# Gates read back from DRAM in four expert layers, one pass over the tokens, and attention on compact tiles

## The chip, the cores and the metric

The kernel runs on one core of a Trainium2 chip. The metric is the device time of one execution in microseconds (us), lower is better. The engines are named as the profile names them: PE multiplies matrices (PEld loads its weights), DVE is VectorE, ACT is ScalarE, POOL is GpSimd, and SP issues most DMAs.

## The reference

An audio tower of four layers works on 2048 tokens of 128 channels, chosen at the start from a longer input. Each layer is a token mixer followed by a mixture of experts; both are added to the stream. The mixers of layers 0, 1 and 3 are recurrences that the change leaves alone. What the change touches computes this:

```
# layer 0: 64 experts of width 64, the best 8 of a token's 4 best groups; at most 256 assignments an expert
y = sum_e gate[t,e] * (silu(x W1[e]) * (x W3[e])) W2[e]          # sigmoid gates, rescaled; 0 past the capacity
# layer 1: 16 experts of width 512, best 4.   layer 2: 8 experts, best 1
out = sum_e gate[t,e] * (relu(x W1[e] + b1[e]) W2[e] + b2[e])
# layer 3: 8 experts of width 256, best 2
g, u = x Wgu[e] + b;  out = sum_e gate[t,e] * ((u + 1) * g * sigmoid(1.702 g) Wd[e] + bd[e])
# layer 2's mixer: 8 heads of 16, softmax within sequences of 32 tokens
scores = Q K^T / 4;  y = softmax(scores) V W_o + x;  out = layernorm(y) * gamma + beta
```

All experts are computed for all tokens, and the gate (zero where an expert isn't chosen) multiplies the result.

## The kernel before

`build` (L2640) lays the layers out one after the other: for layer n a mixer `tn`, then the experts in stages `mnn` (normalise), `mnr` (route), `mnx` (experts) and `mna` (adding the result, turned back, to the stream H). Tokens stand as four groups of 512 (GROUP). In the expert stages channels are on the partitions and tokens along the row, so that a matmul is 128x512.

`route_softmax` (L178, layers 1 to 3) and `route_grouped` (L797, layer 0) make gates with tokens on the partitions. `split_gates` (L273 to L280) cuts them into three bf16 parts, PE turns them (L228, L870), and ACT copies the result to `gateT`, three parts under each other, and, except in layer 0, to `gateF` in float32 (L269, L270, L881).

An expert's gate has to be multiplied with all 128 channels, so one row must stand on 128 partitions. PE does this: a matmul of a constant selector with `gateT` (bf16, 96x512) into the PSUM tile `pg` (L457 and L689).

`product` (L307) multiplies in float32 precision from float32r parts: both operands are split into a high and a low part, and three matmuls (L310 to L312) are summed. The weights are loaded by SP into `W` and split by POOL into `WR` (L336, L340).

`relu_experts` (L397) is written out: for each expert, group of tokens and quarter of the width PE has a first product to `ph`; ACT makes the relu and its high part and DVE the low part `HS` (L546); the second product sums to `py`. ACT copies the gate from `pg` to `GS` once per expert and group, and DVE multiplies and adds up.

`gated_experts` (L580) runs layers 0 and 3 in loops over units (a unit is 128 of the inner channels: two experts in layer 0, half an expert in layer 3). It goes over the tokens in two halves, for which all weights are loaded and split again. A step is one unit and one group: PE makes `pg`, `pa` and `pb`; ACT bends `pa` to `S` (L739); DVE multiplies with `pb` (L773, or two operations with biases) and then with `pg` to `HF` (L781). In layer 3 a plain float32 matmul (L699) sums `W` x `HF` to `acc`. In layer 0 ACT makes the high part of HF (L745) and DVE the low part `HS` (L786), and a product of three matmuls sums to `acc`. After each half ACT copies `acc` to `OT`. Then `add_turned` (L155) turns OT with PE and DVE adds it to H (L174).

`attend` (L1166) loops over 16 tiles of 128 tokens. PE makes the queries of each head with a masked 128x128 weight (L1267), so that the scores of a tile are 128x128 for each of 8 heads (L1274), of which the four 32x32 blocks on the diagonal are used. DVE takes these out, one operation for each of the four sequences, makes the softmax and writes the four blocks back to a zeroed 128x128 tile (L1350 and L1367). PE turns it, multiplies it with the values (L1286), turns the result and multiplies it with W_o (L1298).

Of the kernel before, what the change touches and what calls it, by code (L numbers as in the profile page):

```python
# [13 lines left out]
F32 = mybir.dt.float32  # L14
# [7 lines left out]
P = 128  # L22
# [155 lines left out]
def route_softmax(nc, name, XT, XR, ident, iota, w_router, b_router, E, K, gateT, gateF, weights, bias):  # L178
# [5 lines left out]
    with Stage(nc, name) as st:  # L184
# [8 lines left out]
        gates = st.sb("gates", [P, TILES, P])  # L193
        part16 = st.sb("part16", [P, TILES, E], BF16)
        rest = st.sb("rest", [P, TILES, E])
# [9 lines left out]
        turned_ready = st.sem("turned_ready")  # L205
        chain = st.sem("chain")
        with nc.Block() as block:
            @block.sync
            def _(sp):
                sp.dma_start(wr[:, :], w_router[:, :]).then_inc(loaded, 16)  # L210
                sp.dma_start(br[:, :], b_router.partition_broadcast(P)).then_inc(loaded, 16)
                weights.start_loads(sp)

# [6 lines left out]
            def _(pe):  # L220
# [5 lines left out]
                for g in range(GROUPS):  # L226
                    for t in range(GT):
                        mm = pe.transpose(turned[:, g, t * P:(t + 1) * P], gates[:, g * GT + t, :], ident[:, :])  # L228
                    mm.then_inc(turned_ready, 1)

            @block.vector
            def _(dve):
# [20 lines left out]
                for k in range(K):  # L253
# [3 lines left out]
                    link(nc.vector.tensor_tensor(gates[:, :, 96:96 + E], gates[:, :, 96:96 + E], picked[:, :, :], ALU.add))  # L257
                split_gates(nc, link, gates[:, :, 96:96 + E], [gates[:, :, 32 * i:32 * i + E] for i in range(3)],
                            part16[:, :, :], rest[:, :, :]).then_inc(gates_ready, 1)

            @block.scalar
            def _(act):
# [3 lines left out]
                for g in range(GROUPS):  # L266
                    act.wait_ge(turned_ready, g + 1)
                    s = slice(g * GROUP, (g + 1) * GROUP)
                    nc.scalar.activation(gateT[:, s], turned[0:96, g, :], ACT.Copy)  # L269
                    nc.scalar.activation(gateF[:, s], turned[96:96 + E, g, :], ACT.Copy)  # L270


def split_gates(nc, link, value, parts, part16, rest):  # L273

    link(nc.vector.tensor_copy(part16, value))
    link(nc.vector.tensor_copy(parts[0], part16))
    link(nc.vector.tensor_tensor(rest, value, part16, ALU.subtract))
    link(nc.vector.tensor_copy(part16, rest))
    link(nc.vector.tensor_copy(parts[1], part16))
    return nc.vector.tensor_tensor(parts[2], rest, part16, ALU.subtract)  # L280
# [115 lines left out]

def relu_experts(nc, name, XR, OT, gateT, gateF, selector, weights, b2, E):  # L397

# [7 lines left out]
    with Stage(nc, name) as st:  # L406
# [3 lines left out]
        GS = st.sb("GS", [P, 2, GROUP])  # L410
# [3 lines left out]
        pg = [st.ps(f"pg{i}", [P, GROUP]) for i in range(2)]  # L414
# [4 lines left out]
        gate_made = st.sem("gate_made")  # L419
        gate_read = st.sem("gate_read")  # L420
# [16 lines left out]
        with nc.Block() as block:  # L437
            @block.sync
            def _(sp):
                sp.dma_start(B2[:, :], b2[:, :]).then_inc(bias_loaded, 16)  # L440
                for e in range(RAW - 1, E):
                    if e >= RAW:
                        sp.wait_ge(relu_ready, (e - RAW + 1) * G * C)
                        sp.wait_ge(w_split, e - RAW + 1)
                    weights.load(sp, e)

            @block.tensor
            def _(pe):
                def first(s):
                    e, g, c = place(s)  # L450
                    q = s // C
                    if c == 0:
                        if g == 0:
                            pe.wait_ge(w_split, e + 1)
                        if q >= 2:
                            pe.wait_ge(gate_read, q - 1)
                        pe.matmul(pg[q % 2][:, :], selector[:, e, :], gateT[:, tokens(g)], start=True,  # L457
                                  stop=True).then_inc(gate_made, 1)
# [30 lines left out]
            def _(act):  # L489
                a = nc.scalar  # L490

                def gate(q):
                    act.wait_ge(gate_made, q + 1)
                    if q >= 2:
                        act.wait_ge(gated, q - 1)
                    a.activation(GS[:, q % 2, :], pg[q % 2][:, :], ACT.Copy).then_inc(gate_read, 1)

# [25 lines left out]
                for s in range(STEPS + 1):  # L523
                    if s < STEPS:
                        relu(s)
                        if s % C == 1:
                            gate(s // C)
# [6 lines left out]
            def _(dve):  # L534
# [14 lines left out]
                def gate(q):  # L549
                    dve.wait_ge(summed, (q + 1) * C)  # L550
                    dve.wait_ge(gate_read, q + 1)
                    v.tensor_tensor(GY[:, q % 2, :], GS[:, q % 2, :], py[q % 2][:, :], ALU.mult).then_inc(gated, 1)

# [25 lines left out]

def gated_experts(nc, name, XR, OT, gateT, gateF, selector, sel_at, weights, b2, sections, quick):  # L580

    N = 16  # L590
    B = 4
    TURNS = N // B
    G = HALF // GROUP
    STEPS = B * G
    LAG = 2
    W, WR, BX = weights.W, weights.WR, weights.BX
    with Stage(nc, name) as st:
        if quick:
            B2 = st.sb("B2", [8, P])
            T1 = st.sb("T1", [P, GROUP])  # L600
        else:
            zeros = st.sb("zeros", [96, P], BF16)
        S = st.sb("S", [P, 2, GROUP])
        T2 = st.sb("T2", [P, 2, GROUP])
        HF = st.sb("HF", [P, 2, GROUP])
        HS = st.sb("HS", [P, 2, 2, GROUP], F32R)
        acc = st.ps("acc", [P, G, GROUP])
        pa = [st.ps(f"pa{i}", [P, GROUP]) for i in range(2)]
        pb = [st.ps(f"pb{i}", [P, GROUP]) for i in range(2)]
        pg = [st.ps(f"pg{i}", [P, GROUP]) for i in range(2)]  # L610
        opened = st.sem("opened")
# [2214 lines left out]
```

## Time and profile before

| | us |
|---|---|
| median of 3 runs | 3541.78 |
| lowest, highest | 3541.46, 3542.61 |
| profiled execution | 3536.09 |
| its span | 3534.3 |
| mean granted clock | 0.884 of full speed |
| m0x, from its first matmul to its last | 1352.3 to 1683.3 |
| m1x | 2260.1 to 2648.0 |
| t2x, its loop | 2680.9 to 2807.8 |
| m2x | 2866.6 to 3062.7 |
| m3x | 3352.4 to 3524.6 |

Times of the trace are microseconds from the start of the span. PE's matmuls are pipelined, and their ends are modelled, so what a matmul costs is read from the start of the next one. "x2" at the end of a timeline row is the number of instructions in it; a float32 matmul of 512 columns is two of them. The releaser in brackets is what ended the idle time before.

### The profile page before, as it was taken

The page shows a single profiled execution, that of the slowest core. Times are in us where ns is not written, and L with a number is a line of the kernel's source. Part 1 is how long each engine was busy: PE and PEld are TensorE (multiplying, and loading weights), DVE is VectorE, ACT ScalarE, POOL GpSimd, SP SyncE. Part 2 cuts the span into 40 slices and gives each one's busy share as a digit, 9 for nine tenths or more (in the row PEclk, how much of TensorE's full clock was granted, in tenths as well). Part 3 has the DMA queues.
Part 4 walks back from the last instruction along what each step waited for, and adds up shares of the span by engine and source line. Part 5 has one row for each costly group of instructions (what it writes and reads, how often), then busy time and mean ns, then how long its engine had stood idle before and what let it go on. Part 6 is the DMA issues. An engine that isn't in the chain of part 4 may idle for free. (4 is left out here: it accounts for less than half of the span.)

```text
span 3534.3 us, 33370 instructions
## 1 busy us (share of the span) xinstructions
PE 2676.8 (76%) x9719; PEld 1618.9 (46%) x9719; DVE 2605.6 (74%) x3856; ACT 1452.0 (41%) x2279; POOL 1345.2 (38%) x864
## 2 busy tenths in 40 slices
PE   0677677667767837999479885699997779868499
PEld 0223233322323325666338464477776657523355
DVE  5599799579979967878375566588875658659477
ACT  0544444254354313444243432477763257420222
POOL 1199499439939922444216142100000010024132
PEclk9799799879979968999689898699998879879699
DMA  4055054034424301110000000000000000000011
GB/s 123 17 125 113 13 132 107 18 57 113 87 54 111 93 13 32 39 38 27 28 6 0 19 6 4 31 25 19 25 1 10 0 30 19 4 12 12 10 36 39
DMA packets 83027, 145.59 MB, mean 41 GB/s; under 512 B 11584, under 2 KB 29968, under 8 KB 82544
## 3 DMA queue, kind: packets, MB, share of 16 engines
q1 hardware_dynamic: 82384, 143.00, 16.5%
q0 software_dynamic: 512, 1.05, 0.1%
q8 instruction: 57, 0.93, 0.1%
q14 instruction: 74, 0.61, 0.1%
HBM read 141.92 MB, written 2.10 MB: 41 GB/s over the span
## 5 line engine op out<-in xcount | busy, mean ns | idle before, releaser
L546 DVE TENSOR_TENSOR m1x_HS<-m1x_R,m1x_HS 128x512 fp32r<-128x512 f32 x256 | 177.1, 692 | 91.4 <-ACT m1x_HS L512 85.3
L1010 POOL TENSOR_TENSOR g_H<-g_H,t2x_GB 128x2048 f32<-128x2048 f32 x1 | 4.5, 4497 | 575.1 <-SPq L978 575.1
L505 ACT ACTIVATE m1x_R<-m1x_ph,m1s_W 128x512 f32<-128x512 f32 x256 | 176.8, 690 | 102.5 <-PE m1x_ph L312 100.8
L1576 POOL TENSOR_TENSOR t3xs_QH<-t3xs_HS,t3xa_Q 128x1536 f32<-128x1536 f32 x16 | 62.1, 3879 | 365.0 <-DVE t3xs_HS L1562 365.0
L1928 PE MATMUL t0x1fs_acc<-t0x1fs_HC,g_ident 128*128 128x512 f32 x256 | 134.6, 658 | 37.9 <-POOL t0x1fs_HC L2009 37.8
L1928 PE MATMUL t0x0fs_acc<-t0x0fs_HC,g_ident 128*128 128x512 f32 x256 | 133.8, 653 | 38.6 <-POOL t0x0fs_HC L2009 38.4
L1928 PE MATMUL t0x1bs_acc<-t0x1bs_HC,g_ident 128*128 128x512 f32 x256 | 131.9, 646 | 36.5 <-POOL t0x1bs_HC L2009 36.4
L1928 PE MATMUL t0x0bs_acc<-t0x0bs_HC,g_ident 128*128 128x512 f32 x256 | 130.8, 641 | 37.5 <-POOL t0x0bs_HC L2009 37.4
L2009 POOL TENSOR_TENSOR t0x0fs_HC<-t0x0fs_HS,t0x0fs_CB 128x1024 f32<-128x1024 f32 x64 | 150.8, 2445 | 4.8 <-DMA t0x0fs_CB<-t0x0f_bc_rows 3.7
L2009 POOL TENSOR_TENSOR t0x0bs_HC<-t0x0bs_HS,t0x0bs_CB 128x1024 f32<-128x1024 f32 x64 | 149.1, 2360 | 8.8 <-DMA t0x0bs_CB<-t0x0b_bc_rows 3.8
L2009 POOL TENSOR_TENSOR t0x1bs_HC<-t0x1bs_HS,t0x1bs_CB 128x1024 f32<-128x1024 f32 x64 | 149.2, 2361 | 8.4 <-DMA t0x1bs_CB<-t0x1b_bc_rows 3.7
L2009 POOL TENSOR_TENSOR t0x1fs_HC<-t0x1fs_HS,t0x1fs_CB 128x1024 f32<-128x1024 f32 x64 | 148.7, 2351 | 4.9 <-DMA t0x1fs_CB<-t0x1f_bc_rows 3.6
L739 ACT ACTIVATE m0x_S<-m0x_pa 128x512 f32<-128x512 f32 x128 | 76.6, 598 | 176.5 <-PE m0x_pa L312 176.5
L336 POOL TENSOR_TENSOR m0s_WR<-m0s_W,m0s_ZERO 128x384 fp32r<-128x384 f32 x64 | 64.7, 1012 | 216.0 <-PE m0x_acc L312 215.8
L773 DVE TENSOR_TENSOR m0x_T<-m0x_S,m0x_pb 128x512 f32<-128x512 f32 x128 | 88.1, 688 | 58.8 <-PE m0x_pb L312 55.0
L546 DVE TENSOR_TENSOR m2x_HS<-m2x_R,m2x_HS 128x512 fp32r<-128x512 f32 x128 | 88.5, 692 | 56.0 <-ACT m2x_HS L512 53.0
L310 PE MATMUL m1x_ph<-m1s_XR,m1s_WR 128*128 128x512 f32 x256 | 114.0, 445 | 0.0
L505 ACT ACTIVATE m2x_R<-m2x_ph,m2s_W 128x512 f32<-128x512 f32 x128 | 88.3, 690 | 51.9 <-PE m2x_ph L312 51.1
L310 PE MATMUL m1x_py<-m1x_HS,m1s_WR 128*128 128x512 f32 x256 | 107.0, 418 | 1.8 <-DVE m1x_HS L546 1.0
L312 PE MATMUL m1x_ph<-m1s_XR,m1s_WR 128*128 128x512 f32 x256 | 102.2, 399 | 0.0
L311 PE MATMUL m1x_ph<-m1s_XR,m1s_WR 128*128 128x512 f32 x256 | 101.9, 398 | 0.0
L786 DVE TENSOR_TENSOR m0x_HS<-m0x_HF,m0x_HS 128x512 fp32r<-128x512 f32 x128 | 101.6, 795 | 0.1
(932 smaller groups left out, 8276.8 us busy)
## 6 DMA issues: line engine op xcount, KB each, us to landing
t0x0fs_CB<-t0x0f_bc_rows SPq DMA_DIRECT2D x32, 512.0 KB, 6.4
t0x0bs_CB<-t0x0b_bc_rows SPq DMA_DIRECT2D x32, 512.0 KB, 6.5
t0x1fs_CB<-t0x1f_bc_rows SPq DMA_DIRECT2D x32, 512.0 KB, 6.4
t0x1bs_CB<-t0x1b_bc_rows SPq DMA_DIRECT2D x32, 512.0 KB, 6.9
m0s_W<-in_L_units SPq DMA_DIRECT2D x64, 192.0 KB, 2.4
m1s_W<-in_L_w SPq DMA_DIRECT2D x16, 514.0 KB, 3.6
m3s_W<-in_L_units SPq DMA_DIRECT2D x32, 193.0 KB, 2.4
t0x0fs_BB<-t0x0f_bc_rows SPq DMA_DIRECT2D x21, 256.0 KB, 3.6
```

What stands on the lines that cost most here:

```text
L310: pe.matmul(out, lhsT[0], rhs[0], start=start, stop=False, skip_group_check=True)
L311: pe.matmul(out, lhsT[1], rhs[0], start=False, stop=False, skip_group_check=True)
L312: return pe.matmul(out, lhsT[0], rhs[1], start=False, stop=stop, skip_group_check=True)
L336: pool.tensor_tensor(self.WR[:, j, 0, :], self.W[:, j, 0:self.cut], self.ZERO[:, :], ALU.add).then_inc(self.rounded, 1)
L505: a.activation(R[:, s % 4, :], ph[s % 4][:, :], ACT.Relu, bias=W[:, e % RAW, weights.cut + c:weights.cut + c + 1]).then_inc(relu_ready, 1)
L546: v.tensor_tensor(HS[:, s % 4, 1, :], R[:, s % 4, :], HS[:, s % 4, 0, :].bitcast(F32), ALU.subtract).then_inc(low_made, 1)
L739: nc.scalar.activation(S[:, k % 2, :], pa[k % 2][:, :], ACT.Silu).then_inc(s_ready, 1)
L773: nc.vector.tensor_tensor(T2[:, k % 2, :], S[:, k % 2, :], pb[k % 2][:, :], ALU.mult).then_inc(t2_ready, 1)
L786: nc.vector.tensor_tensor(HS[:, k % 2, 1, :], HF[:, k % 2, :], HS[:, k % 2, 0, :].bitcast(F32), ALU.subtract).then_inc(low_made, 1)
L1576: nc.gpsimd.tensor_tensor(QH[:, j % 2, 0:SPLIT], HS[:, j % 2, 0:SPLIT], Q[:, 0:SPLIT], ALU.mult).then_inc(qh_pool, 1)
L1928: mm = pe.matmul(acc[:, dh, :], ident[:, :], HC[:, m % 3, dh, :], start=False, stop=False, skip_group_check=True)
L2009: nc.gpsimd.tensor_tensor(HC[:, m % 3, :, :], HS[:, m % 5, :, :], rows, ALU.mult).then_inc(hc_made, 1)
```

## The change

**Gates.** The routes no longer cut the gates. PE turns only their E columns, ACT copies them once (`gateF`, in layer 0 `GT_rows`), and SP stores each group's piece to a DRAM tensor `gate_rows`. The expert stage waits for these stores and loads the row of an expert onto all partitions by DMA: 1 MB per expert, into 2 buffers (in layer 0 two of 512 KB per unit, each on 64 partitions, into 3 buffers). All selector matmuls and the ACT copies from `pg` are gone.

```diff
-                split_gates(nc, link, gates[:, :, 96:96 + E], [gates[:, :, 32 * i:32 * i + E] for i in range(3)],
-                            part16[:, :, :], rest[:, :, :]).then_inc(gates_ready, 1)
...
+                for g in range(GROUPS):
+                    sp.wait_ge(turned_read, g + 1)
+                    s = slice(g * GROUP, (g + 1) * GROUP)
+                    sp.dma_start(gate_rows[:, s], gateF[:, s]).then_inc(stored, 16)
...
+                sp.wait_ge(stored, 16 * GROUPS)
+                for e in range(E):
+                    if e >= 2:
+                        sp.wait_ge(gated, (e - 1) * G)
+                    sp.dma_start(GS[:, e % 2, :], gate_rows[e, :].partition_broadcast(P)).then_inc(g_loaded[e % 2], 16)
+                    w = e + RAW - 1
+                    if w < E:
+                        if w >= RAW:
+                            sp.wait_ge(relu_ready, (w - RAW + 1) * G * C)
+                            sp.wait_ge(w_split, w - RAW + 1)
+                        weights.load(sp, w)
```

**Layers 0 and 3.** `gated_experts` becomes `grouped_experts` and `quick_experts`, written out, with one pass over all four groups (four `acc` banks, two `pa`, two `pb`); weights are loaded and split once. The second product of layer 0 is one float32 matmul as in layer 3, so `HS` is gone. DVE multiplies with the gate in layer 0, POOL in layer 3. The result is copied, turned and added group by group at the end of the same stage. Of layer 0 (layer 3 has the same SP loop, with a row every second unit):

```diff
+                sp.wait_ge(stored, 16 * GROUPS)
+                for u in range(UNITS):
+                    if u >= GB:
+                        sp.wait_ge(gated, GROUPS * (u - GB + 1))
+                    for e in range(2):
+                        sp.dma_start(GS[64 * e:64 * (e + 1), u % GB, :],
+                                     gate_rows[2 * u + e, :].partition_broadcast(64)).then_inc(g_loaded[u % GB], 16)
+                    if u >= 1 and u + RAW - 1 < UNITS:
+                        sp.wait_ge(summed, GROUPS * u)
+                        weights.load(sp, u + RAW - 1, (u + RAW - 1) % RAW)
...
+                for s in range(STEPS + 2):
+                    if s < STEPS:
+                        first(s)
+                    if s >= 2:
+                        second(s - 2)
...
+                    pe.matmul(acc[g][:, :], W[:, u % RAW, 2 * P:3 * P], HF[:, s % 3, :], start=(u == 0),
+                              stop=(u == UNITS - 1), skip_group_check=True).then_inc(summed, 1)
...
+                    v.tensor_tensor(T2[:, s % 2, :], S[:, s % 2, :], pb[s % 2][:, :], ALU.mult).then_inc(t_ready, 1)
...
+                    v.tensor_tensor(HF[:, s % 3, :], T2[:, s % 2, :], GS[:, u % GB, tokens(g)], ALU.mult).then_inc(gated, 1)
```

Layer 3's gating:

```diff
+                    pool.wait_ge(t2_ready, s + 1)
+                    if s >= 3:
+                        pool.wait_ge(summed, s - 2)
+                    nc.gpsimd.tensor_tensor(HF[:, s % 3, :], T2[:, s % 2, :], GS[:, u // 2 % 2, tokens(g)],
+                                            ALU.mult).then_inc(gated, 1)
+                    if g == 2 and RAW <= u + 2 < UNITS:
+                        split(u + 2)
```

**Attention.** Eight pairs of tiles instead of 16 tiles, written out. The query weight is 128x128. POOL makes the keys of each head (KM: keys times a mask of the head's lanes, 128x2048 for a pair). The scores of a sequence are one matmul with the 32 queries as stationary and 8 x 32 masked keys as moving columns, into a quarter of PSUM's partitions, so the softmax runs on 128x512 with nothing taken out or written back. ACT repeats x four times, PE makes the values on these (a sequence's 32 tokens on each quarter), and DVE masks them to VB; the context then comes out turned, from 64-column stationaries and 32 moving columns, and goes to W_o.

```diff
+                            mm = pe.matmul(psc[i % 2][q * L:(q + 1) * L, u * NH:(u + 1) * NH, :],
+                                           QT[:, i * W + u * P + q * L:i * W + u * P + (q + 1) * L],
+                                           KM[:, i % 2, :, c], start=True, stop=True)
...
+                                mm = pe.matmul(pct[h * 64:(h + 1) * 64, u * P + q * L:u * P + (q + 1) * L],
+                                               VB[:, i * 8 + u * 4 + q, h, :],
+                                               PT[:, i % 2, u * 2 + h, q * L:(q + 1) * L], start=True, stop=True)
...
+                staggered([(values, 0), (scores, 0), (turn_probs, 1), (output, 3), (context, 2)])
...
+                staggered([(spread_x, 0), (exps, 1), (turned_probs, 2), (turned_context, 3)])
...
+                staggered([(softmax_first, 0), (values, 0), (softmax_second, 0), (output, 3)])
```

The lines are the order of PE, ACT and DVE, each piece with the number of pairs by which it lags.

## Rows read from the trace of the kernel before

**Rows 1.** Windows, m0x, m1x, t2x, m3x: us, busy (count) by engine, clock, DMA, GB/s.

```profile
1352.00:1684.00 332.00, 315.88 (x1284) 215.06 (x1283) 267.09 (x384) 146.40 (x259) 140.34 (x120) 0.99 0.12 36
2260.00:2649.00 389.00, 386.19 (x1601) 285.18 (x1600) 311.53 (x527) 281.96 (x464) 0.00 (x0) 0.99 0.06 17
2680.00:2808.00 128.00, 115.36 (x946) 110.37 (x944) 81.69 (x208) 46.70 (x82) 0.00 (x0) 0.95 0.00 0
3352.00:3525.00 173.00, 167.87 (x581) 105.89 (x580) 138.14 (x192) 49.29 (x69) 52.70 (x140) 0.96 0.12 32
```

**Rows 2.** Waits in m0x, 1360 to 1680: waiter, awaited: us, times, longest.

```profile
PEld m0x_acc L310 <- DVE m0x_HS L786: 39.8, 67, 2.1
```

**Rows 3.** Timeline of TensorE in m1x; columns: start, us, engine, line, operation.

```profile
2332.43 0.40 PE L312 MATMUL m1x_py<-m1x_HS,m1s_WR 128*128 128x512 f32 x1
2332.66 0.39 PE L457 MATMUL m1x_pg<-m1s_gateT,g_sel 96*128 96x512 bf16 x1
2332.71 0.58 PE L310 MATMUL m1x_ph<-m1s_XR,m1s_WR 128*128 128x512 f32 x1
2333.12 0.39 PE L311 MATMUL m1x_ph<-m1s_XR,m1s_WR 128*128 128x512 f32 x1
```

**Rows 4.** Timeline of TensorE in m3x.

```profile
3401.84 1.02 PE L699 MATMUL m3x_acc<-m3x_HF,m3s_W 128*128 128x512 f32 x2
3402.69 0.38 PE L689 MATMUL m3x_pg<-m3s_gateT,g_sel 96*128 96x512 bf16 x1
```

**Rows 5.** Costliest groups, of VectorE in m0x; after the bar: busy us, mean ns, idle before.

```profile
L786 DVE TENSOR_TENSOR m0x_HS<-m0x_HF,m0x_HS 128x512 fp32r<-128x512 f32 x128 | 101.6, 795 | 0.1
L773 DVE TENSOR_TENSOR m0x_T<-m0x_S,m0x_pb 128x512 f32<-128x512 f32 x128 | 88.1, 688 | 58.8 <-PE m0x_pb L312 55.0
```

**Rows 6.** Timeline of m0's route, VectorE and ScalarE.

```profile
1339.11 0.69 DVE L275 CAST m0r_part<-m0r_scores 128x1024 bf16<-128x1024 f32 x1
1343.28 1.22 DVE L280 TENSOR_TENSOR m0r_gates<-m0r_work,m0r_part 128x1024 f32<-128x1024 f32 x1
1350.11 1.09 ACT L881 ACTIVATE m0s_gateT<-m0r_turned 96x512 bf16<-96x512 f32 x2 [0.23 <-PE m0r_turned L870]
```

**Rows 7.** DMA issues; columns: count, KB each, median us to landing.

```profile
t0x0fs_BB<-t0x0f_bc_rows SPq DMA_DIRECT2D x21, 256.0 KB, 3.6
t0x0fs_CB<-t0x0f_bc_rows SPq DMA_DIRECT2D x32, 512.0 KB, 6.4
m0s_W<-in_L_units SPq DMA_DIRECT2D x64, 192.0 KB, 2.4
```

**Rows 8.** A window of t0x, 200 to 300.

```profile
200.00:300.00 100.00, 77.45 (x178) 29.50 (x178) 97.34 (x55) 44.35 (x68) 100.00 (x44) 0.95 0.47 114
```

**Rows 9.** Timeline of m3's route.

```profile
3339.36 0.23 DVE L275 CAST m3r_part<-m3r_gates 128x128 bf16<-128x128 f32 x1
3341.07 3.48 PE L228 MATMUL m3r_turned<-g_ident,m3r_gates 128*128 128x128 f32 x16 [9.39 <-DVE m3r_gates L280]
```

**Rows 10.** Timeline of m3x: the break between halves, and the tail.

```profile
3436.59 1.13 PE L699 MATMUL m3x_acc<-m3x_HF,m3s_W 128*128 128x512 f32 x2 [0.73 <-DVE m3x_HF L781]
3441.81 0.61 PE L689 MATMUL m3x_pg<-m3s_gateT,g_sel 96*128 96x512 bf16 x1
3526.68 2.48 DVE L174 TENSOR_TENSOR g_H<-g_H,m3a_turned 128x512 f32<-128x512 f32 x4 [3.31 <-PE m3a_turned L166]
```

**Rows 11.** Costliest groups, of GpSimd in t0x.

```profile
L2009 POOL TENSOR_TENSOR t0x0fs_HC<-t0x0fs_HS,t0x0fs_CB 128x1024 f32<-128x1024 f32 x64 | 150.8, 2445 | 4.8 <-DMA t0x0fs_CB<-t0x0f_bc_rows 3.7
```

**Rows 12.** Timeline of TensorE in t2x and in t1x.

```profile
2733.62 1.86 PE L1286 MATMUL t2x_pc<-t2x_V,t2x_PT 128*128 x16
2735.33 0.36 PE L1267 MATMUL t2x_pq<-g_XT,t2x_WQ 128*128 x1
1901.05 1.89 PE L2442 MATMUL t1xft_po<-t1xf_WO,t1xft_YT 128*128 128x256 f32 x8
1902.78 0.49 PE L2416 MATMUL t1xft_pyt<-g_ident,t1xft_YG 128*128 128x128 f32 x3
```

More of the change, by code:

```diff
@@ L450, in first @@
                     e, g, c = place(s)
[L451 to L458, printed above, removed]
+                    if c == 0 and g == 0:
+                        pe.wait_ge(w_split, e + 1)
                     if s >= 4:
@@ L656, in _ @@
             def _(sp):
-                if quick:
-                    sp.dma_start(B2[:, :], b2[:, :]).then_inc(opened, 16)
-                for run in runs:
-                    with sp.Fori(0 if run[0] else 1, TURNS) as i:
-                        for j in range(B):
-                            sp.wait_ge(w_split, unit(i, j, run) + 1)
-                            if quick:
-                                sp.wait_ge(summed, unit(i, j, run) * G + 2)
-                            weights.load(sp, i * B + (run[2] * N + j), j)
+                sp.dma_start(B2[:, :], b2[:, :]).then_inc(bias_loaded, 16)
@@ L695, in second @@
-                def second(i, k, run):
-                    j, g = k // G, k % G
-                    if quick:
-                        pe.wait_ge(gated, count(i, k, run) + 3)
-                        pe.matmul(acc[:, g, :], W[:, j, 2 * P:3 * P], HF[:, k % 2, :], start=False, stop=False,
-                                  skip_group_check=True).then_inc(summed, 1)
-                        return
-                    pe.wait_ge(low_made, count(i, k, run) + 3)
-                    product(pe, acc[:, g, :], [WR[:, j, n, 2 * P:3 * P] for n in range(2)],
-                            [HS[:, k % 2, n, :] for n in range(2)], False, False).then_inc(summed, 1)
@@ L741, in high @@
[L741 to L753 removed]
+                    if g == 0:
+                        act.wait_ge(bias_ready, u + 1)
@@ L793, in _, with glu @@
-                for run in runs:
-                    lagged(dve, run, 0 if quick else 1, gate, no_split if quick else low)
-def route_grouped(nc, name, XT, XR, ident, iota, earlier, w_router, b_router, gateT, weights, bias=None):
+                v = nc.vector
+                def glu(s):
+                    dve.wait_ge(s_ready, s + 1)
+                    if s >= 2:
+                        dve.wait_ge(t2_ready, s - 1)
+                    v.scalar_tensor_tensor(T1[:, s % 2, :], pa[s % 2][:, :], BX[:, s // GROUPS % RAW, 0:1],
+                                           S[:, s % 2, :], ALU.add, ALU.mult).then_inc(t1_ready, 1)
@@ L1263, in _ @@
[L1263 to L1274 removed]
+                pe.wait_ge(loaded, 128)
@@ L1300, in _ @@
-                staggered(pe, [(queries, 0), (turn_probs, 2), (turn_context, 3), (scores, 0), (output, 3), (context, 2)])
+                    if i >= 1:
+                        pe.wait_ge(o_read, i)
+                    for u in range(2):
+                        mm = pe.matmul(po[:, u, :], CT[:, i % 2, u * P:(u + 1) * P], WO[:, :], start=True, stop=True)
+                    mm.then_inc(o_made, 1)
+                staggered([(values, 0), (scores, 0), (turn_probs, 1), (output, 3), (context, 2)])
```

710 lines of the change are left out of this document (369 added, 341 removed).

## The prediction

> **What bounds the kernel now.** I read the stretches of the changed stages first, since the page's shares are means over four layers: the windows cut at m0x, m1x, t2x and m3x [rows 1] (m2x is m1x at half the length). In the three expert windows PE is busy 95 to 99% at a granted clock of 0.96 to 0.99, and the next engine, DVE, 80%. Work taken from PE there shortens the stage; work taken from ACT or GpSimd does not. The exception is a stretch in which PE is busy and still waits a little: the waits of m0x show PE's weight load held by the low part of HS (L786) 67 times, 39.8 us in all [rows 2]. In t2x PE is busy 115 of 128 us.
>
> What one PE slot costs is read from starts, since ends are modelled: a 128x512 float32r matmul holds PE for 0.23 us (2332.43 to 2332.66), a selector matmul for 0.05 and the matmul after it for 0.41, so a selector adds 0.23 [rows 3]. The plain float32 matmul of L699 holds it 0.85 (3401.84 to 3402.69) [rows 4]. Those slots are the terms below. The change's reductions are made against the profiled run (3536.1); the median of the runs shown is 5.7 above it, and I carry the difference over unchanged.
>
> **m0 (grouped experts).** Today a step has three products of three matmuls and a selector: 10 slots, 2.33; the window gives 332/128 = 2.59, the rest being the wait for HS. After: two products and one float32 matmul, 6 x 0.233 + 0.855 = 2.25. Per step DVE then has a bend of 0.69 and a gating of two SBUF inputs, at most the 0.80 of L786 [rows 5]: 1.5, under 2.25; ACT has 0.57 (146.4/259). The chain HF, high, low, product, which set today's wait, shrinks to bend, gating, product, with two steps of lag, so I take PE as the bound: 125 x 1.40 + 128 x 0.855 = 284, plus 3 to fill it. The route loses the split (1339.11 to 1344.50, 5.4) and four of eight copies (0.55 each, 2.2) [rows 6], so it ends near 1343.6 instead of 1351.2. Ahead of the first gating stand new DMAs: the store of the rows (128 KB in each of four; 2.4, by the 192 KB of m0s_W, the nearest row) and a broadcast of 1 MB. Broadcasts of 256 and 512 KB land in 3.6 and 6.4 [rows 7], and the slope between them gives 12 for 1 MB. But t0x moves 114 GB/s with its DMA engines busy 0.47 of the time [rows 8]; at 114/0.47 = 243 GB/s 1 MB takes 4.3, with the 2 or so of the smallest transfers 6.3. I take 8, nearer to the second, which is of many transfers under way. First gating near 1354.8 (1343.6 + 2.4 + 8 + 0.8), end 1354.8 + 288 = 1643 instead of 1683, tail 2 shorter (below). **-42** (-36 to -44).
>
> The later gate rows are hidden only as far as the queue lets them: on SP, the rows of unit u+1 stand behind the weights of u+3, and these wait until unit u-1 is summed (the diff's SP loop). From there to the first use are five PE steps, 11.2 us less 0.9 for gating. With D for that moment to landing, D up to 10.3 costs nothing; beyond it the unit takes (D + 7.7)/2. 1 MB at 8 plus some of a 192 KB load (2.4, rows 7) gives 8 to 10, just hidden.
>
> **m1 and m2 (ReLU experts).** Gone are 64 and 32 selectors, 0.23 each: 14.9 and 7.5. The window of m1x has 389 us, 256 steps of 6 slots with 64 selectors make 373; the selector's two PSUM buffers and ACT's copies are part of the 16 of stalls, of which I give back 3 and 1.5. The routes lose the split and the second copy of each pair: the split is 5.4 at 1024 columns [rows 6] and 1.7 at 128 (3339.36 to 3341.07) [rows 9], so 2.2 at the 256 of m1; the copies, now behind transposes that remain, give back 1.2 of their 2.2: 3.4 and 2.9. The first gate rows are needed only after the four relus, the split and py of the first group and then have the whole route's lead; SP waits for the stores with nothing urgent behind it but the next weights. Rows of expert e+1 are issued an expert (over 20 us) ahead. **-21** (-15 to -24) and **-12** (-9 to -14).
>
> **m3 (quick GELU).** Steps are PE-bound now (173 us for 64, with the half's break). After: 6 x 0.233 + 0.855 = 2.25 against 2.48; 64 x 0.23 = 15, and the break between the halves (last product 3436.59, next selector 3441.81) [rows 10] goes with 5.2 less the product of 0.85, so 4.4, and its refill some 2.5: -22. The route is 2.9 shorter, as in m2 [rows 9]. The tail, now copy, transposes and an add of 2.48 that waits 3.31 for transposes [rows 10], is done group by group behind the last products: -2. Gating goes to GpSimd. 128x1024 with two SBUF inputs takes it 2.4 in t0x [rows 11], so 128x512 some 1.2; its splits take 52.7 for 140 operations, five to a unit, so 1.9 [rows 1]. 4 x 1.2 + 1.9 = 6.7 per unit, against PE's 9.0: hidden; latency per step is 0.7 + 0.7 + 0.7 + 1.2 against two steps of 2.25. **-27** (-22 to -30). The load of a gate row is needed every second unit; D over 10.3 costs D - 10.3 seven times.
>
> **t2 (attention).** Now 128 us for 16 tiles. After, eight pairs. By the float32 prices of the trace, a 128-column pass 0.11 and a 256-column one 0.22, two passes a matmul [rows 12]: values 8 x 0.22 = 1.8, scores 8 x 0.43 = 3.4, transposes 0.45, output 0.45, context 16 x 0.22 = 3.6 (16 moving columns cost as much as 128 today, so 32 need cost no less): 9.7. If narrow stationaries (32 and 64 columns, of which the trace has no useful row) halve scores or context it is 8.0 or so. I take 8.6, between the two, as no row is nearer to either. DVE per pair is four 128x512 operations (0.69 each, rows 5), a 128x1024 mask (1.4) and 0.5: 4.7; GpSimd's masked keys, 128x2048, some 4.9 (twice rows 11); both hidden. Start as now, drain 12: 2681 + 69 + 12 = 2762 instead of 2808. **-47** (-37 to -52). Smaller weights (64 instead of 512 KB) come too early to matter, since PE waits for all eight loads.
>
> **Sum.** -42 - 21 - 12 - 27 - 47 = -149: 3536 - 149 = 3387 profiled, **3393** as a median. The bounds add to -119 and -164.
>
> **The rivals.** *Concurrent column tiles in attention* (27%). If matmuls into different quarters of PSUM's partitions overlap, four at once take the scores from 3.4 to 0.9 at best (I take 1.2), two at once the context from 3.6 to 1.8, and PE's sum is 5.7; then a ring sets the pair: scores, maximum and subtraction, mask, values, scores (1.4 + 1.4 + 1.8 + 1.2 + 0.3 = 6.1). 8 x 2.5 = 20 less than the forecast: **3373**. Against it: every 128-wide pair of matmuls in the rows stands one behind the other; for it: none of them is narrow. The Trainium skill ("TensorE: Matmul & The Clock Gate", Part 3: Packing small matmuls — row/col tiling) says that small matmuls whose outputs start at different 32-partition steps run at once, 2.38 times faster for three; no row here shows it, and by that figure the scores would take 1.4, an estimate.
>
> *Late gate rows* (10%): D = 13 (the slope of rows 7 plus some of the weights). m0: (13 + 7.7)/2 = 10.35 a unit, 31 x 1.35 = 42; m3: 7 x 2.7 = 19: **3454**. For: SP's queue order. Against: t0x lands 512 KB in 6.4 with others under way.
>
> *GpSimd sets m3x* (6%): at 2.4 for 128x512, if DVE's traffic doubles it, a unit takes 11.5, 16 x 2.5 = 40: **3433**. L786 with two SBUF inputs takes 0.80 where L773 with one takes 0.69, while GpSimd splits weights beside it [rows 5], so the two engines do disturb each other a little. The Trainium skill ("SBUF — State Buffer", Who interferes with whom) says that the two share a port pair under an exclusive lock, by which this rival would hold; the rows show a seventh, no doubling. Against it stands that m3's DVE operations take only one of their inputs from SBUF.
>
> *The steps don't shorten* (7%): if the wait of rows 2 is not HS's chain but any product's chain, m0 and m3 keep 2.5 to 2.6 a step; only routes, selectors of m1 and m2 and attention count: -149 + 45 + 22 = about **3465**.
>
> *Slower* (4%): the gate rows starve m0x and m3x outright. The time lost is 15.5(D + 7.7) - 279 + 7(D - 10.3), equal to 149 at D = 16.9; at D = 20 it is 218: **3611**. Place: the first gating of each unit. It needs one row of 8 KB, read for 128 partitions, to come at about half the rate of t0x's broadcasts.
>
> **How the numbers follow.** Forecast 46%, 3393. Below it lies the column-tile case, above it the partial forms of late rows and GpSimd; the range 3360 to 3455 takes in the bounds of the sum and these cases, and leaves out 3465 and 3611 and the far ends of the others. What a measurement can tell from no change is 0.2%, 7 us: all cases but the last are faster by far more, so faster 0.95, same 0.01, slower 0.04.
>
> **What would show it.** Right: m0x steps start 2.25 apart, m3x too, with PE's waits on HF short; m1x window near 370; no DMA of gate rows among PE's or DVE's waits but the first of m0; pairs of t2x 8 to 10 apart. Wrong: DVE waiting for GS at each fourth step of m0x; GpSimd busy all through m3x; score matmuls with starts 0.1 apart; a lower granted clock in m0x or m3x, since PE with fewer slots waits more often.

## The result and the profile after

| | before | after |
|---|---|---|
| median of the runs, us | 3542.2 | 3354.31 |
| lowest, highest | 3541.46, 3543.64 | 3353.28, 3355.35 |
| profiled execution, span | 3536.09, 3534.3 | 3355.26, 3353.5 |
| ratio, 95% interval | | 0.9469, 0.9453 to 0.9486 |

The kernel is 188 us faster, 39 more than the 149 forecast, and 6 outside the range. Cut at the ends and starts of the layers, the two traces give:

| stretch | before, us | after, us | difference | forecast |
|---|---|---|---|---|
| m0, end of t0 to start of t1 | 417.8 | 372.4 | -45.4 | -42 |
| m1, end of t1 to start of t2 | 449.4 | 424.3 | -25.1 | -21 |
| t2, attention with its layer norm | 163.7 | 94.3 | -69.4 | -47 |
| m2, end of t2 to start of t3 | 251.9 | 236.5 | -15.4 | -12 |
| m3, end of t3 to the end | 225.2 | 199.7 | -25.5 | -27 |
| t0, t1, t3 (untouched) | | | +1.6, +1.3, -2.9 | 0 |

The sum is -180.8, the difference of the spans. Attention alone makes 22 of the 39; m0, m1 and m2 together 11, less 1.5 of m3; and 7 are the profiled run of before, which lay 6 below its median where that of after lies 1 above.

The windows of the same stages, in the columns of [rows 1]: m0x, m1x, the loop of t2x, m3x, all of after.

```profile
1352.00:1640.00 288.00, 284.32 (x1004) 189.87 (x1005) 163.82 (x254) 75.84 (x127) 45.45 (x56) 0.99 0.58 133
2210.00:2578.00 368.00, 367.25 (x1536) 287.47 (x1534) 308.83 (x523) 257.33 (x402) 0.00 (x0) 0.99 0.17 62
2615.00:2662.00 47.00, 36.82 (x496) 29.44 (x495) 33.99 (x52) 17.61 (x29) 21.63 (x6) 1.00 0.01 2
3192.00:3344.00 152.00, 151.15 (x516) 99.10 (x515) 96.11 (x128) 45.82 (x67) 103.17 (x124) 0.97 0.19 67
```

PE is still busy 99% in the expert stages, as forecast; in m0x the DMA engines went from 0.12 [rows 1] to 0.58, and the only wait of VectorE for a gate row is the first gating's, 3.2 us. Where PE's loads waited 39.8 us for HS in [rows 2], they hardly wait for the gated HF (1360 to 1640, the same columns):

```profile
PEld m0x_acc L791 <- DVE m0x_HF L835: 1.7, 2, 1.4
```

In t2x PE is no longer the bound: 36.8 of 47, with pauses. TensorE's timeline of one pair in after (start, duration), and VectorE's beside it:

```profile
2637.69 2.05 PE L1314 MATMUL t2x_pv<-t2x_WV,t2x_XQ 128*128 128x128 f32 x16 [0.58 <-DVE t2x_VB L1406]
2639.67 1.07 PE L1325 MATMUL t2x_psc<-t2x_KM,t2x_QT 128*32 128x256 f32 x16
2640.67 0.66 PE L1335 MATMUL t2x_ppt<-g_ident,t2x_PB 128*128 128x128 f32 x4
2641.16 0.61 PE L1357 MATMUL t2x_po<-t2x_WO,t2x_CT 128*128 128x128 f32 x4
2641.70 1.13 PE L1347 MATMUL t2x_pct<-t2x_PT,t2x_VB 128*64 128x32 f32 x32
2643.41 0.38 PE L1314 MATMUL t2x_pv<-t2x_WV,t2x_XQ 128*128 128x128 f32 x1 [0.58 <-DVE t2x_VB L1406]
```

```profile
2640.81 0.69 DVE L1412 TENSOR_REDUCE t2x_mx<-t2x_psc 128x16 f32<-128x512 f32 x1 [1.19 <-PE t2x_psc L1325]
2641.54 0.69 DVE L1416 TENSOR_TENSOR t2x_SC<-t2x_psc,t2x_mx 128x512 f32<-128x512 f32 x1
2642.14 1.21 DVE L1406 TENSOR_TENSOR t2x_VB<-t2x_pv,t2x_LM 128x1024 f32<-128x1024 f32 x1
```

From the first row to the last a pair is 5.72. Values take 1.98 (forecast 1.8), but the eight scores 1.00 (forecast at most 3.4) and the 16 contexts at most 1.1 (3.6). And the first row waits for the mask of VectorE: scores end 2640.67, maximum, subtraction, mask, values, scores. That is the ring of the column-tile rival.

The single starts in the trace show the overlap itself. The passes of the scores (two a matmul) come in fours, one for each quarter: four begin within 0.02, the next four 0.22 to 0.24 after them, which is the price of one pass of 256 columns in [rows 12]. Those of the context come in twos, a pair every 0.058. The passes that a window of 2639.75 to 2639.90 touches:

```profile
2639.67 0.42 PE L1325 MATMUL t2x_psc<-t2x_KM,t2x_QT 128*32 128x256 f32 x4
```

### The profile page after: what moved, and what is told of

Same layout as the page of the kernel before. It is cut to its first block and busy times, and to the rows that moved or that the text cites. A ratio compares the mean times of both kernels' runs of the same rounds, so it can differ in the third digit from the quotient of the medians.

```text
span 3353.5 us, 29110 instructions
## 1 busy us (share of the span) xinstructions
PE 2531.6 (75%) x8891; PEld 1513.4 (45%) x8891; DVE 2400.1 (72%) x3486; ACT 1309.0 (39%) x1993; POOL 1326.5 (40%) x792
## 5 line engine op out<-in xcount | busy, mean ns | idle before, releaser
L1295 POOL TENSOR_TENSOR t2x_KM<-t2x_KT,t2x_HM 128x2048 f32<-128x2048 f32 x8 | 28.8, 3604 | 430.8 <-ACT t2x_KT L1368 415.2
L791 PE MATMUL m0x_acc<-m0x_HF,m0s_W 128*128 128x512 f32 x256 | 131.3, 594 | 3.9 <-DVE m0x_HF L835 3.9
L329 POOL TENSOR_TENSOR m0s_WR<-m0s_W,m0s_ZERO 128x256 fp32r<-128x256 f32 x32 | 27.9, 873 | 258.1 <-DMA m0s_W<-in_L_units 257.9
L490 ACT ACTIVATE m2x_R<-m2x_ph,m2s_W 128x512 f32<-128x512 f32 x128 | 88.1, 688 | 53.9 <-PE m2x_ph L305 53.5
L631 POOL TENSOR_TENSOR m3x_HF<-m3x_T,m3x_GS 128x512 f32<-128x512 f32 x64 | 81.7, 1281 | 58.3 <-DVE m3x_T L703 56.1
L303 PE MATMUL m1x_py<-m1x_HS,m1s_WR 128*128 128x512 f32 x256 | 103.2, 403 | 1.5 <-DVE m1x_HS L529 1.3
L303 PE MATMUL m0x_pa<-m0s_XR,m0s_WR 128*128 128x512 f32 x128 | 102.0, 797 | 1.8 <-PEq L887 1.8
L303 PE MATMUL m1x_ph<-m1s_XR,m1s_WR 128*128 128x512 f32 x256 | 102.3, 400 | 0.0
```

Source lines behind the costliest of these rows:

```text
L303: pe.matmul(out, lhsT[0], rhs[0], start=start, stop=False, skip_group_check=True)
L490: a.activation(R[:, s % 4, :], ph[s % 4][:, :], ACT.Relu, bias=W[:, e % RAW, weights.cut + c:weights.cut + c + 1]).then_inc(relu_ready, 1)
L631: nc.gpsimd.tensor_tensor(HF[:, s % 3, :], T2[:, s % 2, :], GS[:, u // 2 % 2, tokens(g)], ALU.mult).then_inc(gated, 1)
L791: pe.matmul(acc[g][:, :], W[:, u % RAW, 2 * P:3 * P], HF[:, s % 3, :], start=(u == 0), stop=(u == UNITS - 1), skip_group_check=True).then_ ...
L1295: nc.gpsimd.tensor_tensor(KM[:, i % 2, :, :], keys, spread(HM[:, :], W), ALU.mult).then_inc(km_made, 1)
```

## The experiments

Two theories stood against each other for the attention. A: matmuls into different partitions of PSUM overlap. B: a matmul with a narrow stationary is cheap by itself. The rest asks for the terms of the other layers.

### The old attention in the new kernel

```diff
-            attend(nc, "t2x", H, XT, XN, ident, ..., "head_mask", "lane_mask")      # eight pairs
+            attend(nc, "t2x", H, XT, XN, ident, ..., "ln_gamma", "ln_beta")         # the 16 tiles of before
```

> The kernel after with the attention of before (16 tiles, masked query weights), all else as after. In the trace of after the attention layer (from the end of its normalisation to the end of its layer norm) is 69 us shorter than before, against the 47 forecast. If the stages add up, this kernel is 69 us slower than after: 3354 + 69 = 3423, and the other layers keep their times (m0 -45, m1 -25, m2 -15, m3 -25 against before). If the attention gained by something of its neighbours (the clock, the loads queued ahead), it is less: by the forecast 3354 + 47 = 3401.

3423.97 us, ratio 0.9686 (0.9669 to 0.9703): 69.7 above after. In the traces t2 is 67.1 longer, m2, whose code is the same, 1.8, and every other stretch within 0.6. So the stages add up but for a microsecond or two, and the attention is worth 67 to 69, not 47. The medians of before beside the two kernels differ by 5, which makes the stretch the surer measure.

### The order of the scores, and of the context

```diff
-                    for u in range(2):
-                        for q in range(QUADS):
+                    for q in range(QUADS):
+                        for u in range(2):
                             c = slice(u * P + q * L, u * P + (q + 1) * L)      # scores_order
```

> The kernel after with only the order of the eight score matmuls of a pair changed: both of one quarter of PSUM's partitions follow each other (0,0,1,1,2,2,3,3 in place of 0,1,2,3,0,1,2,3). Theory A, matmuls into different quarters overlap and those into the same one don't: by the float32 price of 0.43 for 256 columns two in a row stand one behind the other and only neighbours of different quarters overlap, so the eight take five times 0.43 = 2.15 instead of 1.0 and a pair 6.9 instead of 5.72, 9 us in all. Theory B, a matmul with 32 stationary columns is simply cheap: the eight keep 1.0 and the pair 5.72.

```diff
-                    for u in range(2):
-                        for q in range(QUADS):
-                            for h in range(2):
+                    for h in range(2):
+                        for u in range(2):
+                            for q in range(QUADS):
                                 mm = pe.matmul(pct[h * 64:(h + 1) * 64, ...    # context_order
```

> The kernel after with only the order of the 16 context matmuls of a pair changed: eight into the lower 64 partitions, then eight into the upper, in place of in turn. Theory A (overlap between halves): they stand one behind the other and take at least twice the 1.0 of after, 2.1, up to 3.6 if each costs 0.22 alone; PE has about 0.6 to spare in a pair, so the pair grows by 0.5 to 2.0, 4 to 16 us in all. Theory B (64 stationary and 32 moving columns are cheap in themselves): 1.0 as now, no change.

Timeline of TensorE over a pair with the context in the other order:

```profile
2641.82 2.05 PE L1314 MATMUL t2x_pv<-t2x_WV,t2x_XQ 128*128 128x128 f32 x16
2643.80 1.07 PE L1325 MATMUL t2x_psc<-t2x_KM,t2x_QT 128*32 128x256 f32 x16
2644.80 0.66 PE L1335 MATMUL t2x_ppt<-g_ident,t2x_PB 128*128 128x128 f32 x4
2645.29 0.61 PE L1357 MATMUL t2x_po<-t2x_WO,t2x_CT 128*128 128x128 f32 x4
2645.83 1.85 PE L1347 MATMUL t2x_pct<-t2x_PT,t2x_VB 128*64 128x32 f32 x32
2647.61 0.38 PE L1314 MATMUL t2x_pv<-t2x_WV,t2x_XQ 128*128 128x128 f32 x1
```

The context goes from at most 1.1 to 1.78, so the halves do overlap; but alone a matmul of 64 stationary and 32 moving columns costs 0.11 (two passes, one every 0.058), not the 0.22 of the forecast's bound. The 0.7 goes into the 0.58 that PE had to spare, and the pair into 5.79. The scores stay at 1.02 in the other order: my expectation of A was wrong there, and this run alone speaks for B. Both kernels took some 8 us more than after in all (3361.58, 3363.56), but 5 to 6 of them stand in t3, whose code is the same: not an effect of the edits.

### Eight more scores into one quarter

```diff
+                    for u in range(2):
+                        for q in range(QUADS):
+                            pe.matmul(psc[i % 2][0:L, u * NH:(u + 1) * NH, :], QT[...], KM[...], start=True, stop=True)
```

> The kernel after with eight more score matmuls of a pair ahead of the eight, all into the first quarter of PSUM's partitions and all overwritten by the real ones; the output is the same. The order alone did not slow the scores (1.02 instead of 1.00), so it is open whether they overlap at all. Theory A, only matmuls into different quarters overlap: the extra eight stand one behind the other, 8 x 0.43 = 3.4 by the price of 256 columns, and the pair grows from 5.72 to some 9.1 (27 us in all). Theory B, 32 stationary columns are cheap by themselves: the extra eight take 1.0 like the others, the pair 6.7 (8 us in all).

Timeline of TensorE over a pair:

```profile
2640.39 2.05 PE L1314 MATMUL t2x_pv<-t2x_WV,t2x_XQ 128*128 128x128 f32 x16 [1.05 <-DVE t2x_VB L1411]
2642.38 3.42 PE L1324 MATMUL t2x_psc<-t2x_KM,t2x_QT 128*32 128x256 f32 x15
2645.43 0.42 PE L1330 MATMUL t2x_psc<-t2x_KM,t2x_QT 128*32 128x256 f32 x3
2645.64 0.38 PE L1324 MATMUL t2x_psc<-t2x_KM,t2x_QT 128*32 128x256 f32 x1
2645.67 1.21 PE L1330 MATMUL t2x_psc<-t2x_KM,t2x_QT 128*32 128x256 f32 x13
2646.81 0.66 PE L1340 MATMUL t2x_ppt<-g_ident,t2x_PB 128*128 128x128 f32 x4
2649.57 0.38 PE L1314 MATMUL t2x_pv<-t2x_WV,t2x_XQ 128*128 128x128 f32 x1 [0.60 <-DVE t2x_VB L1411]
```

The same eight matmuls take 3.4 into one quarter (L1324) and about 1.1 spread over four (L1330); the real ones even begin among the extra ones (2645.43, before the last extra at 2645.64). The pair is 9.18, 3380.81 us in all. This settles A for the scores: 32 columns are not cheap, they overlap, 3.4 times in fours. Nor is it the overwriting that costs: by the single starts a pass follows the one before it in its quarter after 0.216 among the extra ones, and after 0.22 to 0.24 among the real ones, here, in after and in the other order alike. Only the number of quarters at work differs, and the order within a few matmuls does not matter.

### Scores ahead of values

```diff
-                staggered([(values, 0), (scores, 0), (turn_probs, 1), (output, 3), (context, 2)])
+                staggered([(scores, 0), (values, 0), (turn_probs, 1), (output, 3), (context, 2)])
```

> The kernel after with only PE's order in the attention changed: the scores of a pair ahead of its values. If the pair of 5.72 is set by the ring scores, maximum, subtraction, mask, values, scores (0.14 + 0.73 + 0.60 + 1.27 + 2.0 + 1.0), the scores of the next pair no longer wait for the mask and the pair falls to what PE itself needs, 2.0 + 1.0 + 0.5 + 0.5 + 1.1 = 5.1, 5 us in all. If PE's own sum with its 0.4 pauses before the transposes sets it, it stays at 5.7.

The pair falls to 4.92 (transposes at 2640.35 and 2645.27), with no pause on PE, and the stretch of t2x is 3.8 shorter (77.7 to 73.9); 3348.96 us. The ring set the pair in after. Only the last three intervals between the transposes of full pairs are 4.92, though: the three ahead of them are 6.0 to 8.1, as PE waits 1.5 to 2.3 for the probabilities and the granted clock is 0.50 from 2632.8 to 2639.6. From the first of these transposes to the seventh it is thus 1.6 longer than in after (35.9 for 34.3); the 3.8 come from ahead of the first (1.5) and from behind the seventh (3.9).

### The selector's slot in m1

```diff
+                    if c == 0 and pg:
+                        pe.matmul(pg[g % 2][:, :], selector[:, e, :], selector[:, 0:4, :].rearrange("r a c -> r (a c)"),
+                                  start=True, stop=True)
```

> The kernel after with one more matmul per expert and group in m1, of the selector's form (bf16, 96x512 moving, into a spare PSUM bank that nothing reads); the output is the same. m1x lost 21.2 us in its loop (387.5 to 366.3) where 64 selectors at 0.23 make 14.9 and the forecast gave 3 for stalls. Theory A, the selector costs its slot alone: the loop grows by 15, and the other 6 came from the waits for ACT's copies of the gate. Theory B, the selector costs more than its slot on PE (a change of the matmul's kind): the loop grows by 21.

The loop of m1x grows from 366.3 to 377.8, 11.5 and not 15. The waits of PE's loads for HS, in m1x of before, of after, and of this kernel (us, times, longest):

```profile
PEld m1x_py L310 <- DVE m1x_HS L546: 14.3, 31, 0.5
PEld m1x_py L310 <- issue: 11.7, 49, 0.7
```

```profile
PEld m1x_py L303 <- DVE m1x_HS L529: 12.1, 31, 1.1
PEld m1x_py L303 <- issue: 0.2, 1, 0.2
```

```profile
PEld m1x_pg L452 <- issue: 17.2, 63, 0.3
PEld m1x_py L303 <- DVE m1x_HS L533: 6.1, 16, 1.1
```

By the starts a selector still holds PE for 0.04 and lengthens the matmul after it by 0.18, which makes 14.4 for 64. It halves the wait for HS, so part of that lies in pauses that are there anyway. The starts also give PE's own pauses around the first product of py, all that goes beyond 0.233 from start to start: some 12 us in before, 4.5 in after, 1.7 here. That is where the other 9.7 of the 21.2 stand. In before the loads have waits with no releaser there, 11.7 us, which are gone in after (0.2) and do not come back with the selector alone. Which of the removed pieces (ACT's copy, the wait of PE for it) makes them was not tried.

### Every gate row of m0 loaded twice

```diff
-                        sp.dma_start(GS[64 * e:64 * (e + 1), u % GB, :],
-                                     gate_rows[2 * u + e, :].partition_broadcast(64)).then_inc(g_loaded[u % GB], 16)
+                        for tile in (GX, GS):
+                            sp.dma_start(tile[64 * e:64 * (e + 1), u % GB, :],
+                                         gate_rows[2 * u + e, :].partition_broadcast(64)).then_inc(g_loaded[u % GB], 16)
```

> The kernel after with every gate row of m0x loaded twice (2 MB a unit, the second copy to a buffer that nothing reads). In after the rows land 7.6 us after the moment from which SP may issue them (unit u-1 summed), and by the forecast's recurrence a unit is PE's 9.0 up to 10.3 and (D + 7.7) / 2 beyond. A second megabyte adds about 5 (the second of the two rows lands 2.3 to 2.7 behind the first), D about 12.5, a unit 10.1 and m0x 34 us longer. Against the recurrence: if the rows have more slack than five steps, m0x stays at 297.

m0x takes 384.5 instead of 297.0, 3439.8 us in all. VectorE's wait for the rows in m0x, of after and of this kernel, PE's wait behind it, and windows of this kernel (columns as in [rows 1]: m0x, then two units from their first gating to their sum):

```profile
DVE m0x_HF L835 <- DMA m0x_GS<-m_gate_rows: 3.2, 1, 3.2
```

```profile
DVE m0x_HF L837 <- DMA m0x_GS<-m_gate_rows: 77.4, 26, 8.2
PE m0x_acc L793 <- DVE m0x_HF L837: 62.6, 17, 8.4
```

```profile
1352.00:1720.00 368.00, 309.87 (x997) 201.08 (x998) 167.51 (x251) 74.13 (x124) 48.14 (x56) 0.92 0.91 193
1404.50:1414.70 10.20, 9.46 (x27) 6.16 (x28) 5.24 (x8) 1.79 (x3) 1.87 (x2) 0.83 0.85 175
1427.70:1436.20 8.50, 7.80 (x27) 5.12 (x28) 5.19 (x8) 1.79 (x3) 1.87 (x2) 1.00 1.01 207
```

D, from the sum of unit u-1 to the landing of the rows of u+1, is 12.7 to 15.3 here, 13.9 in the mean, where it is 7.3 to 8.8 in after (units 2 to 29 of each): the late-rows mechanism is real, and the price was too low. The recurrence at D = 13.9 gives (13.9 + 7.7) / 2 = 10.8 a unit; measured is 11.9 (26 units in 308.7). The term that is off is the 7.7 from the first gating of a unit to its sum. It is 8.6 at the least, at a granted clock of 1.00 (last row), and 10.2 in the units in which the clock is 0.83 (second row); the mean is 9.5, and (13.9 + 9.5) / 2 = 11.7.

### m3's gating on VectorE

```diff
-                    nc.gpsimd.tensor_tensor(HF[:, s % 3, :], T2[:, s % 2, :], GS[:, u // 2 % 2, tokens(g)],
-                                            ALU.mult).then_inc(gated, 1)
+                    v.tensor_tensor(HF[:, s % 3, :], T2[:, s % 2, :], GS[:, u // 2 % 2, tokens(g)],
+                                    ALU.mult).then_inc(gated, 1)      # in VectorE's block, one step behind
```

> The kernel after with the gating of m3 on VectorE instead of GpSimd. VectorE then has three operations of 128x512 a step: two of 0.75 and one of 0.69 make 2.2 with hardly a pause, against PE's 2.25. If PE sets m3x, it stays at 157 us (within 3). If VectorE's own pauses between dependent operations count, a step is 2.4 or more and m3x 10 us longer; GpSimd is then what makes the one pass pay in m3.

m3x takes 169.0 instead of 157.3, 3365.89 us in all. VectorE is busy 130.9 of 152 us instead of 96.1, and PE's loads wait for it 45 times, 21.2 us. Its three operations of 0.75, 0.75 and 0.69 are 2.19 of PE's 2.25, and it waits another 7.8 us for ACT (17 times), for which that leaves no room. GpSimd, 103.2 of 152 us busy in after, is the better place.

### The product of three back in m0

```diff
-                    pe.matmul(acc[g][:, :], W[:, u % RAW, 2 * P:3 * P], HF[:, s % 3, :], start=(u == 0), ...
+                    product(pe, acc[g][:, :], [WR[:, u % RAW, n, 2 * P:3 * P] for n in range(2)],
+                            [HS[:, s % 4, n, :] for n in range(2)], u == 0, u == UNITS - 1).then_inc(summed, 1)
...
-                    v.tensor_tensor(HF[:, s % 3, :], T2[:, s % 2, :], GS[:, u % GB, tokens(g)], ALU.mult)
+                    nc.gpsimd.tensor_tensor(HF[:, s % 4, :], T2[:, s % 3, :], GS[:, u % GB, tokens(g)], ALU.mult)
```

> The kernel after with m0's second product again as three float32r matmuls (high part by ACT, low part by VectorE, as before) and its gating on GpSimd, one step more of lag. It undoes the float32 matmul alone. By PE's slots a step is 9 x 0.233 = 2.10 instead of 6 x 0.233 + 0.855 = 2.25, so m0x is 128 x 0.15 = 19 us shorter than after if PE still sets it. VectorE has 1.4 a step, ACT 1.2, GpSimd 1.28 and per unit 2.3 of splits, 7.4 against 8.4. Rival: the longer chain (bend, gating, high, low) or two inputs from SBUF on GpSimd and VectorE at once set the step, as HS did before: m0x is no shorter, or longer than after by up to 40 us at the old 2.59 a step.

The edit changes more than the product: the gating moves from VectorE to GpSimd, the low part takes its place on VectorE, GpSimd splits a third weight, and the product lags by one step more.

3379.57 us, ratio 0.9533 (0.9515 to 0.9551); m0x is 19 longer than in after (316.2), not 19 shorter. The groups of m0x with the gating and the low part, in this kernel and then the gating in after (mean ns behind the busy time):

```profile
L781 POOL TENSOR_TENSOR m0x_HF<-m0x_T,m0x_GS 128x512 f32<-128x512 f32 x122 | 189.2, 1574 | 34.9 <-DMA m0x_GS<-m_gate_rows 30.7 <-issue 2.4 <-DVE m0x_T L850 1.8
L856 DVE TENSOR_TENSOR m0x_HS<-m0x_HF,m0x_HS 128x512 fp32r<-128x512 f32 x121 | 125.8, 1040 | 36.7 <-ACT m0x_HS L830 35.9
```

```profile
L835 DVE TENSOR_TENSOR m0x_HF<-m0x_T,m0x_GS 128x512 f32<-128x512 f32 x126 | 86.1, 684 | 0.0
```

Two operations with both inputs in SBUF, one on each engine, hold each other up: 1574 ns on GpSimd (1281 in m3 of after) and 1040 on VectorE (684). This trace shows it by itself: a low part with GpSimd idle takes 691 ns (16 of them), one beside a gating 1106 (51); a gating with no low part beside it takes 1290 (15), one with at least 600 ns of it 1697 (48).

PE's loads wait 59 times for HS, 53.5 us, but the chain over HS is not what these waits begin with. The first line has GpSimd waiting for gate rows, 30.7 us, and they come in a rhythm of two units, as in this stretch of GpSimd's timeline:

```profile
1436.21 4.23 POOL L781 TENSOR_TENSOR m0x_HF<-m0x_T,m0x_GS 128x512 f32<-128x512 f32 x3 [1.79 <-DMA m0x_GS<-m_gate_rows]
1440.40 1.46 POOL L329 TENSOR_TENSOR m0s_WR<-m0s_W,m0s_ZERO 128x384 fp32r<-128x384 f32 x1
1441.94 1.02 POOL L333 TENSOR_TENSOR m0s_WR<-m0s_W,m0s_WR 128x384 fp32r<-128x384 f32 x1
1442.92 1.74 POOL L781 TENSOR_TENSOR m0x_HF<-m0x_T,m0x_GS 128x512 f32<-128x512 f32 x1
1444.82 4.68 POOL L781 TENSOR_TENSOR m0x_HF<-m0x_T,m0x_GS 128x512 f32<-128x512 f32 x3 [0.15 <-DMA m0x_GS<-m_gate_rows]
```

In 22 of 28 units the first gating begins within 0.1 of the landing of its rows. D is 7.8 as in after, but from the first gating of a unit to its sum are now 11.4 us where after has 9.1, and (7.8 + 11.4) / 2 = 9.6 is the unit measured. So this is the ring of the late rows, closed by a longer way through GpSimd and HS. Where a unit need not wait it starts 8.4 after the one before, less than the 8.99 of after, with GpSimd busy throughout. Had the rows been early, 32 x 0.6 = 19 might have been gained, an estimate; no run shows it. The slower float32 matmul is the better one here, with the rows loaded as they are.

### Three small edits, and two of them

Beside the order above, a semaphore of their own for the first two weights, and the opening bias behind the first products (in m3 likewise):

```diff
+                for tile, src in ((WK, wk), (WQ, wq)):
+                    sp.dma_start(tile[:, :], src).then_inc(first_loaded, 16)
...
+                for s in range(LAG):
+                    first(s)
                 pe.wait_ge(bias_loaded, 16)
                 for g in range(G):
...
-                for s in range(LAG):
-                    first(s)
```

> The kernel after with three small edits: scores ahead of values in the attention (4 us in the run before), the two weights that the attention needs first on a semaphore of their own (PE waits 7.1 us for all eight loads, the first land some 3 earlier), and in m1, m2 and m3 the opening bias matmuls behind the first expert products, so that the wait for their 3 us load is covered. Expected 4 + 3 + 3 x 3 = 16 us faster than after, 3338. If the start of these stages is set by the products at the low clock and not by the load, 7 us, 3347.

> The edits of the two kernels above together. If they are in different stretches they add up: 19 + 16 = 35 us faster than after, 3319. If m0 does not gain, 3338.

> The kernel after with the two edits of the attention alone (scores ahead of values, the first two weights on a semaphore of their own); the opening bias matmuls stay where they are. In the trace of the three edits together the attention layer was 85.0 - 75.7 = 9.3 us shorter than in after, and the expert layers gained nothing. If so, this kernel is 9 us faster than after, a ratio to before of 0.944 against 0.947. If the late bias matmuls did gain what the traces don't show, it is 0.946 or more.

Medians and ratios: the three edits 3350.04, 0.9454 (0.9437 to 0.9471); with the product of three 3368.15, 0.9501, since that product costs 18 here too; the two of the attention 3347.0, 0.9463 (0.9448 to 0.9479). In all three traces the attention with its layer norm falls from 85.0, counted from the end of its normalisation, to 75.7. The bias edit gained nothing in m1 and m2, and 2.2 in m3 (197.5 and 197.6 in its two traces for 199.7). In m1 the first product starts 1.4 behind the start of the route's last copy where it was 10.1 in after, and from there the loop is 8.8 longer (375.1 for 366.3). The granted clock there is 1.00 from 2212.3 to 2215.7, while PE works on the bias matmuls, and 0.50 from 2215.7 to 2225.9, with slots of 0.43 and a wait of 1.60 for HS; in after it is 1.00 from 2219.4 on. The intervals of the totals overlap with that of after, so 9 us are shown for the attention by its stage, and not by the total.

## Why the prediction was wrong

**t2, -47 against -69.4: the wrong rival was preferred.** The step that failed is the price of narrow stationaries, 8.6 for a pair "between the two, as no row is nearer to either". Scores cost 1.0 and context 1.1 instead of 3.4 and 3.6. The 27% rival had the mechanism (overlap, then the ring), and its ring of 6.1 is 5.72. 8 x (8.6 - 5.72) = 23 is all of the miss here. The run with eight extra scores is the proof. The Trainium skill ("TensorE: Matmul & The Clock Gate", Part 3: Packing small matmuls — row/col tiling) gave 2.38 for three; this case shows 3.4 for four quarters, and 1.6 or more for two halves, in float32. The forecast had weighed that "no row here shows it" as evidence against; it was only absence.

**m1 and m2, -21 and -12 against -25.1 and -15.4: right mechanism, a term mis-sized.** The selectors' slots are 0.22 each, as forecast. The term at fault is the pauses given back with them, 3 in m1, where PE's pauses around py went from some 12 to 4.5. In m2 the loop gives 10.7 of the 15.4 (forecast 9); it was not taken apart.

**m0, -42 against -45.4: right.** Route 8.2 shorter (forecast 7.6), first gating done at 1355.05, less the 1.6 by which t0 ended later 1.3 sooner than forecast, last product done at 1641.2 less 1.6, 3 sooner. The unit is 8.99 (9.0). D is 7.3 to 8.8 (8 to 10). The "D up to 10.3 costs nothing" was too wide: three steps and a gating leave out the last product of the unit, 0.85, so that the 7.7 is 8.6 at the least and D may be 9.4 (2 x 8.99 - 8.6, an estimate). The late-rows rival was thus 0.6 us away, and where it was made to happen it cost 87 (5 of them at the first gating) where the rival's recurrence gives 54 for that D: it left out that product, and that PE goes on at a lower clock.

**m3, -27 against -25.5: right.** GpSimd's gating takes 1.28 (1.2). The rival in which it sets the stage did not happen, and moving the work back costs 11.7.

**The steps do shorten** (the 7% rival fell; its own sum gives 3460, not 3465): 2.25 in m0x, with hardly a wait for HF where [rows 2] had 39.8 us for HS. The run with the product of three does not show more of it, since its waits begin with the gate rows.

**The 5.7 "carried over unchanged" was an error of its own**: 7 of the 39. Profiled and other runs of one program differ by several us: t3, whose code nobody changed, takes 236.0 to 242.1 in the traces here, t0 1268.6 to 1276.9, and the medians of before beside these runs were 3536.9 to 3544.9. It belonged into the range, both ways; 7 lower, the low end of 3360 would have held the time, though not the attention's 22.

## What to carry to other kernels

An unshown mechanism is a bound, not a coin: where a row of the trace can't decide, the range has to reach the whole of either case, together with the spread from run to run. Small matmuls can be laid into different partitions of PSUM, and then the ring over the other engines has to be priced, as it becomes the bound. A buffer that arrives just in time has to be priced for the day when it doesn't, with the clock; and fewer PE slots are worth nothing if they lengthen the ring that such a buffer is part of.

## What the hardware showed beyond that

Order within a few matmuls does not matter for the overlap: 1.02 with neighbours in the same quarter, 1.00 in turn. PE's stalls cost more than their length: it stood 62.6 us waiting for HF (3.9 in after), and m0x was 87 longer, with the granted clock at 0.92 instead of 0.99. Starting PE's work earlier did not shorten m1, where the granted clock was 0.50 (the lower of the two levels, 1.2 GHz) again from 2215.7 to 2225.9, and the end did not move. Two-SBUF-input operations on VectorE and GpSimd lengthen each other where they meet, from 691 to 1106 ns and from 1290 to 1697. The Trainium skill ("SBUF — State Buffer", Who interferes with whom) speaks of an exclusive lock; by these rows it is a partial one, as both engines are held up, by some 0.4 us each.
